# Three experts-everywhere tiles per group instead of two, and a new placing of their dense work in the cycles of a fused audio tower

**Profile.** The page is one execution under the profiler, slowest core; times in us unless marked ns, Lnnn a source line. Parts: engine busy times, 40 slices in busy tenths (PEclk is TensorE's granted clock), DMA queues, the critical chain, the costliest instruction groups (busy, mean ns, idle before and its releaser), DMA issues.

```text
span 9530.5 us, 146092 instructions
## 1 busy us (share of the span) xinstructions
PE 7921.6 (83%) x32094; PEld 5856.2 (61%) x32094; DVE 7192.1 (75%) x38094; ACT 5596.1 (59%) x10084; POOL 7081.0 (74%) x7318
## 2 busy tenths in 40 slices
PE   8878788888888888888888888888888888688863
PEld 6666565666656566665666656566665666456631
DVE  2677878787787877888778887877878777777665
ACT  3555565666656566565666656666665666556532
POOL 0777777777777777777777777777777777777777
PEclk8888899999999999999999989999999999889876
DMA  1334445555554555555555555545555555554543
GB/s 33 105 106 131 132 137 152 151 147 149 152 150 148 149 145 154 150 150 150 150 149 150 149 149 149 155 143 149 151 149 153 152 145 149 140 149 132 140 128 101
DMA packets 983202, 1339.57 MB, mean 141 GB/s; under 512 B 599121, under 2 KB 730578, under 8 KB 967570
## 3 DMA queue, kind: packets, MB, share of 16 engines
q0 software_dynamic: 350208, 956.77, 35.3%
q1 hardware_dynamic: 632082, 373.03, 13.8%
HBM read 1203.41 MB, written 126.62 MB: 140 GB/s over the span
## 4 chain that ended last, share of the span: by engine, by line
POOL 60%; issue 20%; PE 11%; DVE 6%; ACT 2%; DMA 1%; POOLq 1%; SPq 0%; DVEq 0%; ACTq 0%
POOL ring L489 60%; DVE ring L1402 1%; PE bank_a L566 1%; PE bank_c L566 1%; DMA ring<-in_experts,expert 1%; PE bank_u L685 1%; PE bank_c L598 1%; PE bank_b L578 1%; PE bank_d L706 1%; PE bank_s L653 1%; PE bank_a L607 1%; PE bank_b L607 1%; PE bank_d L724 0%; DVE half_u L1237 0%; PE bank_a L598 0%
## 5 line engine op out<-in xcount | busy, mean ns | idle before, releaser
L489 POOL DMA_INDIRECT ring<-in_experts,expert x7296 | 7078.4, 970 | 2436.2 <-issue 2398.7
L1402 DVE CUSTOM_DVE_ANT_0 ring<-ring,tok 128x128 f32<-128x128 f32 x7296 | 1619.8, 286 | 724.7 <-DMA ring<-in_experts,expert 704.9
L685 PE MATMUL bank_u<-ring,ident 128*128 128x512 f32 x1824 | 1050.5, 662 | 153.7 <-ACT ring L968 111.0
L968 ACT ACTIVATE ring<-ring,val 128x128 f32<-128x128 f32 x3648 | 1148.0, 390 | 46.3 <-DVE val L1416 46.2
L959 ACT ACTIVATE gelu<-dot 128x16 f32<-128x16 f32 x456 | 98.3, 216 | 1614.3 <-DVE dot L1402 1613.6
L1425 DVE SCALAR_TENSOR_TENSOR acc<-ring,val,acc 128x128 f32<-128x128 f32 x3192 | 903.4, 344 | 12.6 <-DVE val L1416 0.3
L566 PE MATMUL bank_a<-h,dw 128*128 128x256 f32 x3584 | 833.7, 384 | 9.6 <-issue 7.6
L566 PEld LDWEIGHTS bank_a<-h,dw 128*128 128x128 f32 x3584 | 690.9, 193 | 226.6 <-issue 132.6
L566 PE MATMUL bank_c<-h,dw 128*128 128x256 f32 x3584 | 815.9, 378 | 0.0
L706 PE MATMUL bank_d<-dense_q,down 128*128 128x256 f32 x1792 | 555.5, 437 | 296.5 <-DVE dense_acc L1358 225.6
L578 PEld LDWEIGHTS bank_b<-mean_w,square 128*128 128x128 f32 x3072 | 408.4, 203 | 542.8 <-ACT square L902 496.6
(11 more groups left out here) (199 smaller groups left out, 15837.3 us busy)
## 6 DMA issues: line engine op xcount, KB each, us to landing
ring<-in_experts,expert POOLq DMA_INDIRECT x7296
masks_d<-staged SPq DMA_DIRECT2D x112, 1024.0 KB
mask<-masks_d SPq DMA_DIRECT2D x224, 512.0 KB
down<-in_down_t SPq DMA_DIRECT2D x448, 128.0 KB
up<-in_up_b SPq DMA_DIRECT2D x448, 128.0 KB
out<-outt SPq DMA_DIRECT2D x114, 64.0 KB
xin<-in_x SPq DMA_DIRECT2D x32, 200.0 KB
w<-in_w SPq DMA_DIRECT2D x2, 1536.0 KB
```

Source lines behind the costliest of these rows:

```text
L489: pool.indirect_dma_start(ring[:, slot % RING, k, :], None, t["experts"], bass.IndirectOffsetOnAxis(ap=expert[:, g % 2, col:col + 1], axis=0),
L685: mm(bank_u[:, :].rearrange("p (k d) -> p k d", d=DIM), ident[:, :], ring[:, slot % RING, ON_DVE:TOPK, DIM:2 * DIM], start=(head == 0), st ...
L968: last = activate(up_row, up_row, ACT.Copy, scale=val[:, pair % 2, col:col + 1])
L1402: last = v.tensor_tensor_reduce(ring[:, r, k, 0:DIM], ring[:, r, k, 0:DIM], tok[:, g % 2, 0:DIM], 1.0, 0.0, ALU.mult, ALU.add, d[:, col:co ...
```

**Old kernel.**

| what | before |
|---|---|
| median of 3 runs | 9506.46 us (9502.39 to 9507.19) |
| the profiled execution / its span | 9532.29 us / 9530.5 us |
| GpSimd busy | 7081.0 us (74%), 7296 indirect DMAs of 970 ns, 2398.7 us idle put down to "issue" |
| VectorE busy | 7192.1 us (75%) |
| TensorE busy | 7921.6 us (83%), granted clock 0.91 |
| ScalarE busy | 5596.1 us (59%) |
| chain that ended last | GpSimd 60%, issue 20%, TensorE 11%, VectorE 6% |
| moved by DMA | 1339.57 MB, 141 GB/s |

**Computes.**

```python
# h: conv embedding, layer norm, 8 x (depthwise conv, layer norm, 128->384->128 MLP), final layer norm
h = h + attention(layernorm(h))                     # linear attention, 8 heads
q = layernorm(h)
s, idx = top_k(sub_scores(q), 8)                    # 2 x 128 keys per head
best_s, best_pos = top_k(pair_sums(s), 8)           # 8 experts of 128*128 per head
x = gelu(einsum('nd,nhkd->nhk', q, w_down[indices]))
out = h + einsum('nhk,nhkd->nd', x * softmax(best_s), w_up[indices])
```

**Change tried.** Per group (head and body) three tiles instead of two go through all experts, so that 13 tiles instead of 14 are gathered, and a group has 52 cycles instead of 56. A burst now handles four blocks of experts for one tile (before: two blocks for two tiles at once), and a group has 96 bursts instead of 64 and 48 set pieces instead of 32. A cycle has four places for pieces, "first", "third", "fourth" and "second", and a piece is begun, gated and finished at new points of the cycle on each engine; the layer-norm centring and squaring are split in halves around one of them. The spare matmuls (`keep_busy`) are gone. The ring has eight slots instead of seven, and to make room the depthwise-convolution weights stay in DRAM and are loaded layer by layer into two buffers. The row sums on TensorE go into 128 columns with four matmuls instead of 512 columns with one.

```diff
-RING = 7
+RING = 8
...
-GTILES = 14
+GTILES = 13
...
-GROUP = 2 * P
-BURSTS = NKEY // 2
+DTILES = 3
+GROUP = DTILES * P
+
+BLOCKS = 4
+BURSTS = DTILES * NKEY // BLOCKS
...
+PLACES = ("first", "third", "fourth", "second")
...
-HEAD = dict(sizes=(4, 3, 3, 4), dense=(1, 2), copies=(12, 24), listing=(14, 15, 18, 19, 30, 31, 34, 35),
-            soft=(20, 36), turns=(21, 37), scatter=tuple(range(22, 54)))
-BODY = dict(sizes=(3, 4, 3, 4), ahead=AHEAD, dense=(0, 2), copies=(0, 24), listing=(7, 8, 10, 11, 28, 30, 32, 35),
-            soft=(12, 36), turns=(12, 36), scatter=tuple(range(13, 29)) + tuple(range(37, 53)), end=54,
-            bursts=(tuple(range(13)) + tuple(range(29, 37)) + (53,),
-                    tuple(range(12)) + (13, 15, 17, 19, 20, 21, 22, 23, 24, 25, 27, 29, 30, 33, 34, 35)
-                    + (37, 38, 39, 40, 41, 43, 45, 47, 48, 49, 50, 51, 52, 53)))
-TAIL = dict(sizes=(4, 4, 4, 4), ahead=AHEAD, last=True, end=60,
-            bursts=(tuple(range(60)), tuple(range(8, 16)) + tuple(range(28, 32)) + tuple(range(44, 60))))
+def spots(cycles, *places):
+    return tuple((c, p) for c in cycles for p in PLACES if p in places)
+
+
+HEAD = dict(sizes=(4, 3, 3, 3), dense=(1, 2, 3), copies=(12, 24, 36),
+            listing=(14, 15, 16, 18, 26, 27, 28, 30, 38, 39, 40, 42), soft=(20, 32, 44),
+            turns=((20, "second"), (32, "second"), (44, "second")),
+            sets=spots(range(21, 29), "first", "second") + spots(range(33, 41), "first", "second")
+            + spots(range(45, 49), "first", "third", "second") + spots((49, 50), "first", "second"))
+BODY = dict(sizes=(4, 3, 3, 3), dense=(1, 2, 3), copies=(12, 24, 36),
+            listing=(14, 15, 16, 18, 26, 27, 28, 30, 38, 39, 40, 42), soft=(20, 32, 44),
+            turns=((21, "first"), (33, "first"), (45, "first")),
+            sets=spots(range(21, 25), "third", "second") + spots(range(25, 33), "second")
+            + spots(range(33, 37), "third", "second") + spots(range(37, 45), "second")
+            + spots(range(45, 49), "third", "second") + spots((49, 50), "third", "fourth", "second")
+            + spots((51,), "third", "second"),
+            free=spots(range(52), "first") + spots(range(21), "second") + spots(range(25, 33), "third")
+            + spots(range(37, 45), "third") + spots(range(11), "third"),
+            end=(51, "fourth"))
...
+TAIL = dict(sizes=(4, 4, 4, 4), last=True, end=(60, "first"),
+            free=spots(range(8), "first") + spots(range(8, 60), "first", "second"))
...
-        dw = sb("dw", [P, LAYERS * TAPS, DIM])
+        dw = sb("dw", [P, 2, TAPS, DIM])
...
-        down = sb("down", [P, 2, 2, P])
-        up = sb("up", [P, 2, 2, DIM])
-        mask = sb("mask", [P, 2, GROUP // STAGED, 4, STAGED])
-        gate = sb("gate", [P, 2, GROUP])
+        down = sb("down", [P, 2, BLOCKS, P])
+        up = sb("up", [P, 2, BLOCKS, DIM])
+        mask = sb("mask", [P, 2, P // STAGED, BLOCKS, STAGED])
+        gate = sb("gate", [P, BLOCKS, P])
         dense_acc = sb("dense_acc", [P, GROUP])
...
+            def load_dw(m, k):
+
+                sp.wait_ge(centred, at(2, m * 2 * LNS + 2 * (k + 1)))
+                sp.dma_start(dw[:, (k + 1) % 2, :, :], dw_d[(k + 1) % LAYERS]).then_inc(dw_in[(k + 1) % 2], 16)
...
-                mm(bank_u[:, :].rearrange("p (k d) -> p k d", d=DIM), ident[:, :],
-                   ring[:, slot % RING, ON_DVE:TOPK, DIM:2 * DIM], start=(head == 0), stop=(head == PH - 1))\
-                    .then_inc(row_summed, 1)
+                for k in range(ON_DVE, TOPK):
+                    last = mm(bank_u[:, 0:DIM], ident[:, :], ring[:, slot % RING, k, DIM:2 * DIM],
+                              start=(head == 0 and k == ON_DVE), stop=(head == PH - 1 and k == TOPK - 1))
...
-                for a in range(2):
-                    last = mm(bank_d[:, a * GROUP:(a + 1) * GROUP], down[:, i % 2, a, :], dense_q[:, :],
+                d = BLOCKS * i // NKEY
+                for a in range(BLOCKS):
+                    last = mm(bank_d[:, a * P:(a + 1) * P], down[:, i % 2, a, :], dense_q[:, d * P:(d + 1) * P],
                               start=True, stop=True)
...
             def gather_up(q, i):
 
                 pe.wait_ge(gated_d, at(4, (q - 1) * BURSTS + (i + 1)))
-                for a in range(2):
-                    last = mm(bank_d[:, 0:GROUP], up[:, i % 2, a, :], gate[:, a, :], start=(a == 0), stop=(a == 1))
+                for a in range(BLOCKS):
+                    last = mm(bank_d[:, 0:P], up[:, i % 2, a, :], gate[:, a, :], start=(a == 0), stop=(a == BLOCKS - 1))
                 last.then_inc(burst_made, 1)
...
-                begun = c > 0 or plan.burst
-                idle = st is None and not (plan.last and c < AHEAD)
+                summed = c > 0 or plan.burst
                 late = st in (ATTN_AT, ATTN_AT + 1)
                 if late:
                     sum_rows(q, 2 * c - 2)
...
                 if st == ATTN_AT:
                     qkv(m)
                 if k is not None:
-                    centre(m, k)
-                if idle and plan.front.get(c - 1, (0, 0))[1] == STAGES - 1:
-                    pe.wait_ge(normed, at(17, (q * QUAD + plan.front[c - 1][0]) * 2 * LNS + 2 * LNS))
-                if idle and c - 1 in plan.second:
-                    keep_busy(bank_a, 2)
-                second_done(q, plan, c - 1)
-                if begun and not late:
+                    centre(m, k, (0,))
+                done(q, plan, c - 1, "second")
+                if k is not None:
+                    centre(m, k, (1,))
+                begun(q, plan, c, "first")
+                if summed and not late:
                     sum_rows(q, 2 * c - 2)
                 if c % CHUNKS == TURN_AT and c in plan.lists:
                     _, i, _, _, place = plan.lists[c]
...
                 if k is not None:
                     variance(m, k)
                 if st == ATTN_AT:
-                    keep_busy(bank_b, 6)
                     kv(m)
-                if idle:
-                    keep_busy(bank_a, 3)
-                dense_begun(q, plan, c)
                 if k is not None:
                     spread_std(m, k)
-                if begun and not (late and st == ATTN_AT + 1):
+                done(q, plan, c, "first")
+                if summed and not (late and st == ATTN_AT + 1):
                     sum_rows(q, 2 * c - 1)
+                begun(q, plan, c, "third")
                 if st in MLP_AT:
                     hide(m, MLP_AT[st])
                 if st == LN_ATTN_AT:
...
                 if st == ATTN_AT:
                     mix(m)
                     spread_den(m)
-                    keep_busy(bank_b, 2)
                     attn_out(m)
-                if idle:
-                    keep_busy(bank_a, 1)
-                dense_done(q, plan, c)
+                done(q, plan, c, "third")
+                begun(q, plan, c, "fourth")
                 if st in MLP_AT:
                     project(m, MLP_AT[st])
-                if idle:
-                    keep_busy(bank_a, 1)
-                second_begun(q, plan, c)
+                done(q, plan, c, "fourth")
+                begun(q, plan, c, "second")
                 next_scores(q, plan, c + 1)
...
-                soft = c % CHUNKS == 0
-                if k is not None and not soft:
-                    nc.scalar.preload_act_table(ACT.Sqrt)
                 if k is not None:
-                    squares(m, k)
-                if soft:
+                    squares(m, k, (0,))
+                done(q, plan, c - 1, "second")
+                if k is not None:
+                    squares(m, k, (1,))
+                begun(q, plan, c, "first")
+                if c % CHUNKS == 0:
                     place = plan.soft_place(c)
                     exps(q, place)
                     if c in plan.soft:
                         exps(q, place + 1)
-                    if k is not None:
-                        nc.scalar.preload_act_table(ACT.Sqrt)
                 if k is not None:
+                    nc.scalar.preload_act_table(ACT.Sqrt)
                     roots(m, k)
-                dense_begun(q, plan, c)
                 if c % CHUNKS == TURN_AT and c in plan.lists:
                     _, _, g, _, place = plan.lists[c]
-                    copy_turned(q, g, place + CHUNKS + 1)
+                    copy_turned(q, plan, g, place + CHUNKS + 1)
                 scale_rows(q, 2 * c)
+                done(q, plan, c, "first")
+                begun(q, plan, c, "third")
...
-                dense_done(q, plan, c)
-                second_begun(q, plan, c)
+                done(q, plan, c, "third")
+                begun(q, plan, c, "fourth")
+                done(q, plan, c, "fourth")
+                begun(q, plan, c, "second")
...
-                dots(q, 2 * c)
+                dots(q, plan, 2 * c)
                 if attn:
                     clamp_qk(m)
-                second_gated(q, plan, c - 1)
```

(144 more changed lines are left out.)

262 lines of the change are left out of this document (124 added, 138 removed).

**Outcome.** New time over old: 1.1805, so slower.

The changed kernel took 11213.43 us against 9504.85 us before, medians of four runs each: 1.1805 times as long, 95% interval 1.1782 to 1.1828. The prediction was 9210 us.

A forecast was written before the change was run, and what follows sets the result against it. Gathers were taken to set the pace (9506 - 571 = 8935 us) except in the body, where dense work on TensorE and VectorE loses 280 us: 8935 + 280 = 9215; predicted 9210 us, range 8960 to 9410.

The forecast's parts named there:

- the gathers set the pace before: Body before the change: 942 gathers start in 1200 us, 1.274 us each, and GpSimd waits only for their issue.
- 448 of them at 1.274 us are worth 571 us: Seven groups: removing 64 gathers from each saves 571 us, giving 8935 us if GpSimd still set the pace everywhere.
- head and tail keep the gathers' pace: Head and tail: less dense work per cycle than the body, so no loss was added to 8935 us there.
- an MLP cycle with three pieces takes about 21 us: Body, TensorE: 1.5 more pieces, at most 1.03 us a stage, lengthen 18.36 us to about 21 us, above 20.4.
- the lighter stages and the eighth ring slot give part of the loss back: Body cycles: lighter stages and an eighth ring slot recover part of the gathers' waits for slots; no separate size given.
- a mean body cycle of 21.3 us instead of 20.4: Body: the mean cycle grows by 0.9 us, so 6 x 52 x 0.9 = 280 us of the 571 are lost.
- VectorE, which was to rise to nearly 90%: Body: VectorE's busy share rises from 79% to nearly 90% with the added bursts and set pieces.
- The way named to the other side: Body: handovers stretch the mean cycle to 22.5 us, adding 655 us, about 9590 us in all; chance of slower 0.12.

**Why the prediction was wrong.**

The main cause of the measured time is the third tile's dense work (its bursts and set pieces, and the expert selections that feed them), in a cycle whose chain of waits has no room for it. With all pieces of dense work left out the changed kernel took 8869 us, at the gathers' pace. With two tiles of dense work in the old order inside the cycle, and the third tile neither gathered nor computed, it took 9293 us; with three tiles in the same old order 10688 us. That is 1395 us for the third tile, more than twice the 571 us that its gathers cost before; in the new places it is 1128 us (11213 against 10085). The new places of the pieces are the second cause: 526 us with three tiles (11213 against 10688) and 793 us with two (10085 against 9293). Even with two tiles of dense work as before and the 448 gathers gone, the old order gave back only some 210 of the 571 us (9293 against 9505).

- That the gathers set the pace before, and that 448 of them at 1.274 us are worth 571 us: right, for without pieces the gathers started every 1.261 us, and the kernel took 8869 us where the prediction had 8935 for that pace.
- That head and tail keep the gathers' pace: right for the tail (1256 us after the change, 1284 before). Wrong for the head: 1210 us against 1050 without pieces. It has no bursts, but its cycles with two set pieces took up to 33 us.
- That an MLP cycle with three pieces takes about 21 us: it took 23.9 us with three bursts and 26.4 with two bursts and a set piece, and more in every fourth cycle, where a tile's softmax stands (31.6 us with three bursts). TensorE's own work was estimated about right: in one such cycle it was 22.85 us less a gap of 1.46, so 21.4. The gap was left out, and the waits of set pieces were too.
- That the lighter stages and the eighth ring slot give part of the loss back: wrong for the stages. Cycles without any front stage took 26.1 us, since set pieces fill them; those with a front stage other than the MLP took 18.9 to 32.7 us, and cycles with an extra selection 28 to 34 us. What the eighth slot is worth was not separated; with it GpSimd still waited 2238 us for slots and lists of experts.
- So the step that failed is the term "a mean body cycle of 21.3 us instead of 20.4". The cycle was 27.25 us (1417.2 us per turn of the body over its 52 cycles). The difference of nearly 6 us, over 6 x 52 cycles, is 1860 us of the 2003 by which the prediction was too low; most of the rest is the head, about 150 us over the gathers' pace. The step added busy times of single engines. But a piece is a relay (TensorE, ScalarE, VectorE, TensorE, VectorE for a burst) in engines that run in program order, and a handover can hold up the front's own relay in the same cycle. The waits fit this: the busy shares of the engines fell while the time rose, VectorE, which was to rise to nearly 90%, ended at 66%, and its gates waited 812.5 us for ScalarE's gelu instead of 29.2.
- The way named to the other side, handovers that stretch the mean body cycle to 22.5 us (9590 us in all), was the right mechanism and much too small.

What was not the main cause: with spare matmuls put back the clock rose from 0.84 to 0.90 and the time fell by 198 us only; with the one-hot rows made a step ahead it fell by 190 us; with the first piece begun behind the layer norm's statistics by 25 us, less than the spread of 38 us between runs of the changed kernel. In that last case the delay had moved: TensorE's wait for the statistics fell from 745 to 235 us, but its wait for gates rose from 172 to 767. These single moves were each measured alone, and which of the other new points (the finish of the last piece between the halves of the centring, the third piece ahead of the MLP, the root's table behind the squares) make up the rest of the order's 526 us was not separated. Nor does the price of the third tile separate its bursts from its set pieces and extra selections. The larger DMA traffic (1753 MB instead of 1340) was not tested alone, but little waits for it: 118.8 us of TensorE for loads of expert rows and 150.8 us of ScalarE for stores of masks, and DMA is 2% of the chain that ended last.

**What to carry to other kernels.**

Before more work is put into a loop that one engine paces, measure the length of the consumers' chain without that engine. What one engine waits is no measure of the room. Before the change VectorE waited 704.9 us for gathered rows, which looked like slack; with two tiles in the old order it still waited 403.6 us for them, and that kernel was already 424 us slower than the one without pieces. Price a piece of work that crosses engines by what the cycle grows when it is added (here 180 to 224 us per body turn for one tile), not by its busy time on any one of them. Two runs, one with the new work left out and one with two of the three tiles, would have shown this before the third tile was built.

**What the runs showed of the hardware that was not expected.**

Splitting TensorE's row sum from one matmul into 512 columns into four of 128 cost next to nothing at the full clock: 0.86 us from its start to the next start before, 0.89 us after. The gathers were slightly faster without the dense pieces, 1.261 us each instead of 1.274 before, while the DMA share was 0.41 instead of 0.53; that the share is the reason is not shown. And a low clock by itself did not break the gathers' pace: the run without pieces had a granted clock of 0.84 in the same 1200 us (0.82 over the whole run) and took the least time of all.
